# Factors of later trios of constant nodes: loaded four trios at a time, copied into place by ScalarE

**Profiler page.** The page is one execution under the profiler, slowest core; times in us unless marked ns, Lnnn a source line. Parts: engine busy times, 40 slices in busy tenths (PEclk is TensorE's granted clock), DMA queues, the critical chain, the costliest instruction groups (busy, mean ns, idle before and its releaser), DMA issues.

```text
span 1295.1 us, 25238 instructions
## 1 busy us (share of the span) xinstructions
PE 929.8 (72%) x5554; PEld 722.8 (56%) x5554; DVE 821.1 (63%) x1923; ACT 467.8 (36%) x759; POOL 756.4 (58%) x921
## 2 busy tenths in 40 slices
PE   7889866847978979696895895899668889920000
PEld 7776312317757768575784784778457777820000
DVE  9687688965574746555464476447624446748886
ACT  4431123004334343333433433443334433413445
POOL 3477407634556566555664664766457746658884
PEclk9888875868999989797997997999879999965555
DMA  8932489324436272635526624752367689568998
GB/s 307 376 101 46 107 300 391 111 82 121 114 129 203 93 236 83 222 105 196 174 86 205 179 82 142 223 149 89 129 203 206 205 255 361 185 190 266 318 327 295
DMA packets 118205, 245.82 MB, mean 190 GB/s; under 512 B 20130, under 2 KB 21090, under 8 KB 118142
## 3 DMA queue, kind: packets, MB, share of 16 engines
q1 hardware_dynamic: 73838, 132.54, 28.8%
q0 software_dynamic: 31680, 89.43, 24.0%
q10 hardware_dynamic: 12624, 23.14, 4.8%
HBM read 130.10 MB, written 114.96 MB: 189 GB/s over the span
## 4 chain that ended last, share of the span: by engine, by line
PE 46%; DMA 19%; DVE 11%; issue 10%; POOL 8%; ACT 3%; POOLq 1%; DVEq 1%; ACTq 0%; SPq 0%
DMA rows<-h_rows,slot 9%; PE ps_a L1881 8%; PE ps_y L1910 7%; PE ps_y L1915 7%; PE ps_y L1911 7%; DMA h_rows<-rows 4%; POOL rows L846 3%; POOL rows L767 3%; DMA rows<-h_rows,idx 3%; PE ps_y L1748 3%; PE ps_a L1728 2%; DMA constant_factors<-row_factors 2%; DVE agg_t L963 2%; PE ps_y L1906 2%; PE ps_z L1767 2%
## 5 line engine op out<-in xcount | busy, mean ns | idle before, releaser
L1881 PE MATMUL ps_a<-sel,rows 128*128 128x128 f32 x2080 | 296.0, 294 | 60.7 <-DMA rows<-h_rows,slot 43.3
L1881 PEld LDWEIGHTS ps_a<-sel,rows 128*128 128x128 f32 x2080 | 264.6, 202 | 96.2 <-issue 92.6
L767 POOL DMA_INDIRECT rows<-h_rows,slot x230 | 221.0, 961 | 91.4 <-issue 66.4
L795 POOL TENSOR_TENSOR s_lo<-agg_t,s_hi 128x512 fp32r<-128x512 f32 x122 | 157.5, 1293 | 113.3 <-ACT s_hi L1600 113.2
L1595 ACT ACTIVATE agg_t<-ps_a 128x508 f32 x260 | 155.3, 597 | 188.0 <-PE ps_a L1881 168.0
L1910 PE MATMUL ps_y<-w_all,s_hi 128*128 128x512 f32 x488 | 190.6, 391 | 1.1 <-ACT s_hi L1600 0.4
L1911 PE MATMUL ps_y<-w_all,s_hi 128*128 128x512 f32 x488 | 189.9, 389 | 0.0
L1355 DVE TENSOR_TENSOR agg_t<-ps_a,agg_t 128x4 f32 x260 | 43.0, 165 | 179.9 <-ACT agg_t L1595 169.4
L1915 PE MATMUL ps_y<-w_all,s_lo 128*128 128x512 f32 x488 | 130.4, 389 | 0.0
L1227 DVE TENSOR_SCALAR sel<-iota,by_tile 128x128 f32<-128x128 f32 x284 | 102.0, 362 | 42.7 <-PE ps_a L1870 24.9
L1400 DVE BATCH_NORM_STATS2 small<-ps_y 128x6 f32<-128x512 f32 x122 | 85.1, 698 | 66.3 <-PE ps_y L1915 66.3
(11 more groups left out here) (330 smaller groups left out, 1465.5 us busy)
## 6 DMA issues: line engine op xcount, KB each, us to landing
h_rows<-agg_t SPq DMA_DIRECT2D x2, 22528.0 KB, 65.7
h_rows<-rows SPq DMA_DIRECT2D x92, 256.0 KB, 2.0
h_rows<-rows ACTq DMA_DIRECT2D x87, 256.0 KB, 4.5
out<-agg_t SPq DMA_DIRECT2D x78, 256.0 KB, 4.4
agg_t<-in_x SPq DMA_DIRECT2D x19, 1024.0 KB, 13.4
rows<-in_Ws SPq DMA_DIRECT2D x32, 256.0 KB, 2.7
w_raw<-in_Ws SPq DMA_DIRECT2D x28, 256.0 KB, 4.4
rows<-h_rows,slot POOLq DMA_INDIRECT x230, 3.7
```

The lines of the kernel that those rows point to most:

```text
L767: g.indirect_dma_start(out=rows[:, k, :], out_offset=None, in_=table[:, :], in_offset=bass.IndirectOffsetOnAxis(ap=slot[:, k:k + 1], axis=0))\
L795: g.tensor_tensor(s_lo[:, k, :, :], agg_t[:, :, bass.ds(c * P, P)], s_hi[:, k, :, :].bitcast(f32), ALU.subtract).then_inc(lo_ok, 1)
L1881: m = mm(ps_a[k % GS][:, b, :], rows[:, k, b * P:(b + 1) * P], sel[:, k % GS, :], start=True, stop=True)
```

**Old kernel.**

- time, median of 3 runs: 1296.19 us (1295.29 to 1296.88)
- the profiled execution: 1297.03 us, span 1295.1 us
- TensorE matmul busy: 929.8 us (72%)
- VectorE busy: 821.1 us (63%)
- GpSimd busy: 756.4 us (58%)
- ScalarE busy: 467.8 us (36%)
- DMA `constant_factors<-row_factors` on the chain that ended last: 2% of the span
- mean granted clock of TensorE: 0.847 of full speed

**Task.**

```python
def layer(h, params):
    W, b, g, beta = params
    h = h * norm_out
    agg = jax.ops.segment_sum(h[src], dst, num_segments=n)
    agg = agg * norm_in
    out = agg @ W + b
    out = _layer_norm(out, g, beta)
    out = jax.nn.gelu(out, approximate=False)
    return (out, None)

h, _ = jax.lax.scan(layer, features, (Ws, bs, ln_g, ln_b))
x = _layernorm(x + h, axis=-1)
```

**Patch.** There is now one load for four later trios at a time. GpSimd issues it in the product stage of the layer before, after its last low half and before the last two reciprocal roots, into `agg_t` (whose sums have been read by then). In the constant stage ScalarE copies each later trio's factors from there to the tile of factors, when the products of the trio before it are done, and TensorE waits for that copy. GpSimd's loop of loads at the head of the sum stage is gone. VectorE's clearing of `agg_t`'s last columns and first column moves from the head of the sum stage to behind the last products of the constant stage. The table of factors in DRAM gets a wider pad in front (1152 more elements per row) for loads that reach past the first node.

```diff
+            def load_quads(L, trios, end):
+                pool.wait_ge(lo_ok, done(end))
+                pool.sem_inc(tick, 1)
+                size = QUAD * TRIO * P
+                with pool.Fori(0, quads_of(trios)) as q:
+                    row = within(rb - q * size - (QUAD + 1) * (TRIO * P) + PAD, 0, PADDED)
+                    g.dma_start(quad_fac[:, bass.ds(q * size, size)].bitcast(f32r),
+                                both(coef_d[:, L - 1, bass.ds(row, size)], size)).then_inc(quad_in, 16)
...
             def sum_stage(L, table, its, ib, pb, constants):
                 landed = None
                 if L > 0:
-                    with pool.Fori(1, constants[0]) as n:
-                        pool.wait_ge(co_pe, (constants[1] + n) * TRIO)
-                        pool.sem_inc(tick, 1)
-                        load_factors(L, n)
                     stored(pb * 2)
...
-            def w_stage(pairs, pb):
+            def w_stage(L, pairs, pb, trios):
...
                         inverse(base + c + k, k)
+                if L + 1 < LAYERS:
+                    load_quads(L + 1, trios, base + nb)
                 inverse(base + nb - 2, 0)
                 inverse(base + nb - 1, 1)
...
             def sum_stage(L, its, pb, ib, nb, constants):
                 base = pb * 2
                 dve.wait_ge(lo_ok, done(base))
                 dve.sem_inc(dve_tick, 1)
-                zero_tail(nb - 2)
-                v.memset(agg_t[:, :, 0:1], 0.0).then_inc(zero_ok, 1)
                 if L == 0:
+                    clear(nb)
...
                     dve.wait_ge(co_pe, (cb + trios) * TRIO)
                     dve.sem_inc(dve_tick, 1)
+                    clear(nb)
                 select(tile + AHEAD - 1, AHEAD - 1).then_inc(sel_ok, 1)
...
+            def place_factors(n, g):
+                hold(co_pe, n * TRIO)
+                at = (((g - 1) >> 2) * QUAD + (QUAD - 1) - ((g - 1) & (QUAD - 1))) * (TRIO * P)
+                a.activation(co_fac.rearrange("r a n -> r (a n)"),
+                             quad_fac[:, bass.ds(within(at, 0, 2 * PADDED), TRIO * P)], ACT.Copy).then_inc(fac_up, 1)
...
-            def constant_stage(L, trios, cb):
-                with act.Fori(0, trios) as g:
+            def constant_stage(L, trios, cb, quads):
+                constant_trio(L, cb, 0)
+                hold(quad_in, quads * 16)
+                with act.Fori(1, trios) as g:
+                    place_factors(cb + g, g)
                     constant_trio(L, cb + g, g)
...
                 pe.wait_ge(t_ok, done(pb * 2))
                 pe.sem_inc(pe_tick, 1)
-                with pe.Fori(0, trios) as g:
-                    pe.wait_ge(co_in, (cb + g) * 16 + (L + 1) * 16)
+                pe.wait_ge(co_in, L * 32)
+                trio(cb)
+                with pe.Fori(1, trios) as n:
+                    pe.wait_ge(fac_up, cb + n - (L - 1))
                     pe.sem_inc(pe_tick, 1)
-                    for k in range(TRIO):
-                        pe.wait_ge(co_h, done((cb + g) * TRIO - TRIO + k + 1))
-                        pe.sem_inc(pe_tick, 1)
-                        mm(ps_co[k], co_fac[:, k, :], co_vec, start=True, stop=True).then_inc(co_pe, 1)
+                    trio(cb + n)
```

More of the change, by code:

```diff
@@ L32 @@
 TRIO = 3
+QUAD = 4
+PAD = (QUAD + 1) * TRIO * P - SLACK
 ITS_MIN, PAIRS_MIN, TRIOS_MIN = 1, 3, 2
@@ L84, in build @@
     rank_d = nc.dram_tensor("node_rows", (P, NR), i32).ap()
-    coef_d = nc.dram_tensor("row_factors", (KINDS, LC, SLACK + RUNS * CR), f32).ap()
+    coef_d = nc.dram_tensor("row_factors", (KINDS, LC, PAD + SLACK + RUNS * CR), f32).ap()
     vec_d = nc.dram_tensor("row_vectors", (LAYERS, 2 * KINDS, D), f32).ap()
@@ L340, in build @@
         co_pe = sem("constant_products_done")
+        quad_in = sem("later_factors_in")
+        fac_up = sem("later_factors_placed")
         co_h = sem("constant_gelu_done")
@@ L459, in trio_row, with both, quads_of @@
             return within(rb - (g + 1) * (TRIO * P), 0, SLACK + PADDED - TRIO * P)
-        def both(factors):
-            return factors.bitcast(f32r).unsqueeze(0).to_broadcast([2, KINDS, TRIO * P])
+        def both(factors, size):
+            return factors.bitcast(f32r).unsqueeze(0).to_broadcast([2, KINDS, size])
+        def quads_of(trios):
+            return within((trios + (QUAD - 2)) >> 2, 1, (N // (TRIO * P) + QUAD - 1) // QUAD)
+        quad_fac = agg_t[0:2 * KINDS, :, :].rearrange("p a n -> p (a n)")
         FULL = N // P
@@ L491, in _ @@
             for n in range(2):
-                sp.dma_start(coef_d[n * 3:n * 3 + 2, :, 0:SLACK].rearrange("a l (b n) -> (a l) b n", b=2),
-                             b_rows[32:32 + 2 * LC, 0:SLACK // 2].bitcast(f32).unsqueeze(1).to_broadcast([2 * LC, 2, SLACK // 2]))\
+                sp.dma_start(coef_d[n * 3:n * 3 + 2, :, 0:PAD + SLACK].rearrange("a l (b n) -> (a l) b n", n=TRIO * P),
+                             b_rows[32:32 + 2 * LC, 0:TRIO * P].bitcast(f32).unsqueeze(1).to_broadcast([2 * LC, QUAD + 1, TRIO * P]))\
                   .then_inc(fill_st, 16)
             sp.dma_start(coef_d[2, :, :].rearrange("l (p n) -> p l n", n=P),
-                         ones_w[0:(SLACK + RUNS * CR) // P, :].bitcast(f32).unsqueeze(1).to_broadcast([(SLACK + RUNS * CR) // P, LC, P]))\
+                         ones_w[0:(PAD + SLACK + RUNS * CR) // P, :].bitcast(f32).unsqueeze(1).to_broadcast([(PAD + SLACK + RUNS * CR) // P, LC, P]))\
               .then_inc(fill_st, 16)
@@ L536, in _ @@
                     sp.sem_inc(sp_tick, 1)
-                    sp.dma_start(coef_d[n:n + 2, :, bass.ds(c * CR + SLACK, CR)].rearrange("k l (p n) -> p (k l) n", n=RUN),
+                    sp.dma_start(coef_d[n:n + 2, :, bass.ds(c * CR + PAD + SLACK, CR)].rearrange("k l (p n) -> p (k l) n", n=RUN),
                                  halves.bitcast(f32).rearrange("p k l n -> p (k l) n")).then_inc(fac_st, 16)
@@ L771, in load_factors @@
             def load_factors(L, n):
-                own = coef_d[:, L - 1, bass.ds(trio_row(rb, n), TRIO * P)]
-                g.dma_start(co_fac.rearrange("r a n -> r (a n)"), both(own)).then_inc(co_in, 16)
+                own = coef_d[:, L - 1, bass.ds(trio_row(rb, n) + PAD, TRIO * P)]
+                g.dma_start(co_fac.rearrange("r a n -> r (a n)"), both(own, TRIO * P)).then_inc(co_in, 16)
+            def load_quads(L, trios, end):
[6 more added lines that the diff above has]
+                                both(coef_d[:, L - 1, bass.ds(row, size)], size)).then_inc(quad_in, 16)
             def sum_stage(L, table, its, ib, pb, constants):
@@ L837, in _ @@
                     load_factors(L + 1, 0)
-                w_stage(pairs, pb)
+                w_stage(L, pairs, pb, counts[2])
             g.engine_nop().then_inc(lo_ok, 2)
@@ L1328, in zero_tail, with clear @@
                               zcol[:, :].unsqueeze(2).to_broadcast([P, KB, 2 * P])).then_inc(v_tail, 1)
+            def clear(nb):
+                zero_tail(nb - 2)
+                v.memset(agg_t[:, :, 0:1], 0.0).then_inc(zero_ok, 1)
             def sum_stage(L, its, pb, ib, nb, constants):
@@ L1627, in w_stage @@
                          bass.ds(within(rb + (nb - n) * P, 0, ROWS - P), P))
-            counts = layer_counts(act, 0)
+            counts, quads = layer_counts(act, 0), 0
             for L in range(LAYERS):
@@ L1632, in _ @@
                 if L > 0:
-                    constant_stage(L, trios, cb)
+                    quads = quads_of(trios) + quads
+                    act.compute_val(quads)
+                    constant_stage(L, trios, cb, quads)
                 sum_stage(L, its, pb, ib)
@@ L1860, in constant_stage, with trio @@
             def constant_stage(L, pb, trios, cb):
+                def trio(n):
+                    for k in range(TRIO):
+                        pe.wait_ge(co_h, done(n * TRIO - TRIO + k + 1))
+                        pe.sem_inc(pe_tick, 1)
+                        mm(ps_co[k], co_fac[:, k, :], co_vec, start=True, stop=True).then_inc(co_pe, 1)
                 pe.wait_ge(t_ok, done(pb * 2))
                 pe.sem_inc(pe_tick, 1)
-                with pe.Fori(0, trios) as g:
-                    pe.wait_ge(co_in, (cb + g) * 16 + (L + 1) * 16)
+                pe.wait_ge(co_in, L * 32)
+                trio(cb)
+                with pe.Fori(1, trios) as n:
+                    pe.wait_ge(fac_up, cb + n - (L - 1))
                     pe.sem_inc(pe_tick, 1)
-                    for k in range(TRIO):
-                        pe.wait_ge(co_h, done((cb + g) * TRIO - TRIO + k + 1))
-                        pe.sem_inc(pe_tick, 1)
-                        mm(ps_co[k], co_fac[:, k, :], co_vec, start=True, stop=True).then_inc(co_pe, 1)
+                    trio(cb + n)
             def sum_stage(L, its, ib):
```

**Forecast.** The prediction took a short serial loop, where later trios' products wait for factors, to bound the kernel where the change acts. Its sum was 1296.2 - 10 + 8 + 3 = 1297 us, no change, with a range of 1290 to 1304 us.

**Outcome.** New time over old: 0.9952, so close to no change.

The changed kernel takes 1291.71 us (median of 10 runs, 1287.7 to 1294.27), beside 1296.4 us for the kernel before in the same runs (10 runs, 1292.05 to 1302.35). The ratio worked out from these runs is 0.9952, with a 95% interval of 0.9934 to 0.9970 (the quotient of the two medians, 0.9964, lies in it): faster by about half a per cent, where no change was forecast.

What follows compares the result with a forecast made beforehand.

Steps and rivals of the forecast that it cites:

- the price of the large load in the product stage: Product stage's end: GpSimd's load takes 2.4 us against 1.2 us of slack, delaying VectorE 1.2 us seven times, 8 us.
- the prediction's own sum: Whole kernel: 1296.2 us less 10 for the trios, plus 8 for the load, plus 3 off the path, 1297 us.
- The spacing of the trios: Constant stage: a trio takes about 5.3 us instead of 5.65 to 6.2; twelve later trios gain 10 us in all.
- ScalarE's copy would come behind the stores: Constant stage: ScalarE copies factors after the previous trio's GELUs and stores (copy 0.5 us, waiting and registers 0.5 us).
- Off the path in layers with one later trio: Short layers: TensorE goes on with the gathers' landing, so 3 us of the gain is not on the path.
- The way to slower: Constant stage: stores hold every trio at its old pace, only 1.2 to 1.6 us per layer remain, 1306 us; slower given 0.32.

**Why the prediction was wrong on the outcome, and right on most of its terms.**

The forecast was 1297 us, no change, within 1290 to 1304 us; the kernel took 1291.7 us, a ratio of 0.9952 (0.9934 to 0.9970) to the kernel before.

The words used here: a *trio* is 384 constant rows, made by three matmuls, three GELUs and three stores. A layer's later trios are those behind its first; layers 1 to 4 (counted from 0) have one, layers 5 to 7 have two, two and four. The *spacing* is the time from a trio's first matmul to that of the next. The *bridge* is a run of nine extra matmuls between a layer's sums and its products; layers are timed from bridge to bridge.

**The main cause of the gain** is that the first later trio of a layer no longer waits for a load issued on demand. In the three layers with several later trios it came 7.2 to 8.1 us after the first trio before the change, and 5.4 us after it now; these layers got 7.8 us shorter, of 400.5, and all other layers together did not get shorter (layers 1 to 4 took 310.3 us before and 311.7 after). The load that it waited for took 4.9 to 5.2 us to land in these layers. With the trios fast and GpSimd's gathers put back behind them, the kernel kept the gain (ratio 0.9957), and 6.9 of the 7.9 us by which these layers were then shorter were spacing. With the gathers early and the first later trio slowed by 2.6 to 3.1 us, these three layers took 404.0 us in place of 392.7, and the kernel was slower than the one before (1.0034).

**The term that failed: the price of the large load in the product stage.** The prediction gave GpSimd 2.4 us for the issue of four trios' factors at the product stage's end, against 1.2 us of slack, and so 1.2 us in each of seven layers, 8 us. The trace has 1.4 us for it: 0.71 us of waiting and registers and 0.67 us of issue, and nothing worth counting for the loop's end. Against the slack that leaves 0.2 us per layer, and VectorE's last centring (the subtraction of the mean from a tile of products, for which the first trio waits) came 0.13 to 0.65 us later after the bridge, 2.3 us in all seven layers. Moving the load to where GpSimd is idle for 1.9 us shortened the way to the first trio by just 0.2 to 0.3 us in six of the layers (the kernel as a whole took 1298.8 us then, a ratio of 0.9997, since the load met stores there). The mechanism was right (issued twice, the load cost another 0.6 us per layer in six of seven, whole), and the size was off by a factor of four. With 2 us in place of 8 the prediction's own sum gives 1291 us. That this is so near the measured 1291.7 us is partly luck: the sum has no term for what is told in the next paragraph, nor for the 2.7 us by which layers 5 to 7 got shorter behind their last trio. What had been estimated too long is the loop around the load: from its start to the root behind it there is little but the issue.

**Even this was given back.** The stretch from the bridge to the first trio is as long as before (307.5 us in all seven layers, and 307.9 us before), though VectorE ends later. The first trio's matmuls begin 0.30 to 0.40 us after VectorE's last centring ends, and began 0.75 to 0.90 us after it before. That the change took the first trio out of TensorE's loop is the likely reason, by its size and place; it was argued and not tested.

**The spacing of the trios: right.** 10 us were predicted for the twelve later trios; the spacings add up to 78.1 us before and to 69.3 us after, 8.9 us less. That ScalarE's copy would come behind the stores, so that only a part of TensorE's 61.0 us of waiting would go, was right as well: 53.1 us are left. From the last store's issue to the products it gave 1.0 us, for waiting and copy; it takes 1.6 us in six layers and 2.0 in one, with 0.4 us from the copy's end to the products, which had no term. The gain was put on the wrong trios, though, with 0.5 to 1 us for each in the short layers. It all came from first later trios; a further one, which came 5.5 to 5.8 us after the trio before it when it waited for a load, comes no sooner behind the chain of GELU, store, copy and matmul.

**Off the path in layers with one later trio: right.** The prediction took 3 us back for these layers, because TensorE goes on there with the landing of gathers. They gained 3.8 us of spacing and none of it in time. Their gathers start behind the stores of the previous layer's rows, and came 0.06 to 0.42 us later than before. Slowing their later trio by 2.7 us each cost 1.4 us in all four.

**The way to slower** that the prediction named was the stores: a trio's GELUs wait for the stores of the trio before. It was real but small. These waits rose from 0.4 to 5.4 us in all, most of them where the gathers, now early, share the transfers with the stores (with the gathers put back they were 1.1 us); one spacing went up to 7.29 us and fell back to 5.49 us when the gathers were held. That the earlier gathers would bring little was the prediction's silence rather than its reasoning, since it weighed them in short layers only.

**What stays open.** All five traces with the change reach the first bridge 0.9 to 4.7 us later than the one trace of the kernel before (334.7 us). The change writes a wider pad into the table of factors there, but one trace of before doesn't tell this from the spread of that stage, and it wasn't tried. Nor is it shown why layers 5 to 7 got 2.7 us shorter behind their last trio: with the gathers put back 0.7 us of this were left, and with the first later trio slowed and the gathers early none.

**What to carry to other kernels.**

A prefetch helps where the awaited transfer is the last thing to arrive in a chain that repeats; where the next wait is for something else, as in the layers with one later trio, even 2 us earlier is worth nothing. Price an added issue by the slack of the engine at that very place, from the rows around it, and by the transfers that it will meet: a load that delayed its engine by 0.3 us per layer at one place delayed nothing on that engine a few instructions later, and yet made seven layers 5.4 us longer there (709.8 in place of 704.4 us), in good part by holding up stores. And early transfers aren't free gifts: the gathers that started up to 18 us sooner took from the stores what they gave.

**What the runs showed of the hardware.**

A load of only 60 KB made 256 KB stores land in 3.7 us in place of 2.1. The transfer view of the kernel with the load between the roots, the 7 us from 378 us on, in 40 slices (busy share of the 16 DMA engines in tenths, then GB/s):

```profile
DMA  9991000000001006999405999410111111100000
GB/s 386 398 363 47 0 0 0 0 0 0 0 0 1 0 0 129 386 351 363 152 0 222 410 374 363 152 70 12 47 47 59 47 59 47 47 12 0 0 0 0
```

When the stores have moved most of their bytes at 350 to 410 GB/s, a tail of about 1.7 us is left in which a tenth of the DMA engines moves 47 to 59 GB/s. What moves in it belongs to the stores and not to the load. The queues from 382.7 to 385 us (packets, MB, share of 16 engines; q1 has SyncE's stores, q0 GpSimd's transfers):

```profile
q1 hardware_dynamic: 36, 0.07, 7.5%
q0 software_dynamic: 2, 0.00, 0.1%
```

That is an eighth of the 512 KB of the two stores, as much as two engines of 16 would have to move. The Trainium skill has a rule that fits, in "DMA: Bandwidth & Descriptors", section "Why a DMA increments its semaphore by 16 and not by 1": a DMA runs on the largest number of engines up to 16 that divides the slowest dimensions of both its patterns, except some direct copies issued by GpSimd, which get 16. By that rule the load, of 2 by 5 rows into 10 partitions, would run on two engines, and two at the 27 GiB/s per engine that the page states would move 58 GB/s, an estimate. The trace agrees with a tenth of the engines, up to 59 GB/s and an eighth of the stores' bytes left over, but no run here changed the load's shape. So the stores' share on the engines that the load had taken seems to have come last, and a store was done only with it; which engines moved what is not in the views shown.

The same page says, in "Issuing engines are not separate DMA queues", that transfers issued by different engines run on the same 16 DMA engines and interleave. The trace agrees: gathers issued by GpSimd stretched the wait for ScalarE's stores, and with it a spacing in layer 7 from 5.49 to 7.29 us.

ScalarE's copy of 10 x 384 elements took 0.52 us, as the prediction had put it, but from the last store's issue to the copy's start it took another 1.0 us in layer 1 and 0.7 us in the six layers behind it, where 0.5 had been assumed.
